# Gated cross-attention with a routed MLP: DVE's order of work inside a tile, the order of the first tiles, and one routing group of four in place of two of two

### Which function is being tuned?

```python
def _L0_xattn_ref(x, context, Wq, Wk, Wv, Wo, bo):
    q = (x @ Wq).reshape(B, S, HEADS, DIM_HEAD).transpose(0, 2, 1, 3)
    k = (context @ Wk).reshape(B, L, HEADS, DIM_HEAD).transpose(0, 2, 1, 3)
    v = (context @ Wv).reshape(B, L, HEADS, DIM_HEAD).transpose(0, 2, 1, 3)
    attn = jax.nn.softmax(jnp.einsum('bhsd,bhld->bhsl', q, k) * scale, axis=-1)
    out = jnp.einsum('bhsl,bhld->bhsd', attn, v)
    return out.transpose(0, 2, 1, 3).reshape(B, S, INNER) @ Wo + bo

def _L0_ffn_ref(hidden_states, Wr, W1, b1, W2, b2):
    router_probs = jax.nn.softmax(x @ Wr, axis=-1)
    expert_idx = jnp.argmax(router_probs, axis=-1)
    p_max = jnp.max(router_probs, axis=-1, keepdims=True)
    ...                       # outs: every expert's gelu(x @ w1 + b1) @ w2 + b2
    next_states = jnp.einsum('te,etd->td', onehot, outs)
    return (p_max * next_states).reshape(b, s, d)

x = x + jnp.tanh(g_xattn[0]) * _L0_xattn_ref(_layernorm(x, axis=-1), ctx_768, ...)
x = x + jnp.tanh(g_ffn[0]) * _L0_ffn_ref(_layernorm(x, axis=-1), ...)
```

### What does the change do?

Four things are moved, and no operation is changed. DVE takes the reciprocals of a tile ahead of the copies to `xnT` and `vw`, and its routing work is spread: maximum and difference ahead of the next head maxima, the marks at the end of the tile's turn, the expert's mark and the count one tile later, the gate at once after the sum that it inverts. POOL inverts the last eight standard deviations one tile earlier. Ahead of the loop, the scores of tile 3, the transposes of tile 1's probabilities and those of the third pair of `x` tiles are put among or behind the values of the heads, and the loops of TensorE and DVE begin with tile 1, with `attend` of tile 0 in it. Tiles 8 to 11 are one group of four, so there are five groups in place of six, and their four scatters are due in POOL's turn of tile 15 and behind it.

```diff
--- before.py
+++ after.py
@@ -45,7 +45,7 @@
     NW = 6
     DROP = float(2 * NTOK)
 
-    GROUPS = ((0, 4), (4, 4), (8, 2), (10, 2), (12, 2), (14, 2))
+    GROUPS = ((0, 4), (4, 4), (8, 4), (12, 2), (14, 2))
 
     PIECES = ((0, 3), (3, 2))
     assert D == P and HPC == 2 and H == 8 and B == 4 and HC * D == 512 and NCH == 5 and TB == 4
@@ -382,7 +382,7 @@
             to_scatter = []
             for t in range(1, T):
                 normalise(t)
-                if t == 2:
+                if t == 1:
                     invert_std1(2, 2 * TB, T)
                 if (g := group_of(t - 2)) is not None:
                     invert_std2(g)
@@ -391,7 +391,8 @@
 
                 for _ in range(min(len(to_scatter), 1 if t < 12 else 2)):
                     scatter(*to_scatter.pop(0))
-            assert not to_scatter
+            for t, g in to_scatter:
+                scatter(t, g)
             g = len(GROUPS) - 2
             scatter(GROUPS[g][0], g)
             invert_std2(g + 1)
@@ -653,21 +654,26 @@
             for h in range(2, 4):
                 values_of_head(h)
             transpose_probs(0)
-            for h in range(4, H):
+            for h in range(4, 6):
                 values_of_head(h)
+            scores(3)
+            for h in range(6, H):
+                values_of_head(h)
+            transpose_probs(1)
             turn_piece(0)
             turn_piece(1)
-
-            for t in range(T):
-                if 2 < t + 2 < T:
+            transpose_x(2)
+
+            for t in range(1, T):
+                if 3 < t + 2 < T:
                     scores(t + 2)
                 if t % 2 == 0 and t // 2 + 2 < NPAIR:
                     transpose_x(t // 2 + 2)
                 if (k := piece_in(t)) is not None:
                     turn_piece(k)
-                if t >= 1:
+                if t >= 2:
                     transpose_probs(t)
-                    attend(t - 1)
+                attend(t - 1)
                 if (g := group_of(t - 3)) is not None:
                     ranks(g)
             ranks(len(GROUPS) - 2)
@@ -888,6 +894,7 @@
             copy_xT(0)
             deviations(0, 0, TB)
             normalise_x(1)
+            statistics(2)
             head_max(0)
             x_logits(0)
             head_max(1)
@@ -906,55 +913,62 @@
             head_max(2)
             deviations(1, TB, 2 * TB)
             x_logits(2)
-            for h in range(2, H):
+            invert_sums(1)
+            for h in range(2, 6):
                 empty_vwT(h)
+            head_max(3)
+            x_logits(3)
+            for h in range(6, H):
+                empty_vwT(h)
+            normalise_x(2)
+            statistics(3)
             piece(0)
             piece(1)
-            invert_sums(1)
-            normalise_x(2)
-
-            for t in range(T):
+            aggregate(2 * TB, T)
+            copy_xT(2)
+
+            for t in range(1, T):
                 if t >= 2:
-                    invert_sums(t)
                     residual(t - 2)
                     residual_stats(t - 2)
                 if (g := group_of(t - 4)) is not None:
                     own_rank(g)
-                    own_place(g)
                     sum_exps(g)
-                    invert_sum(g)
                 if t >= 2:
                     aggregate_x2(t - 2)
-                if t in (0, 1):
-                    statistics(2 + t)
-                if 2 < t + 2 < T:
+                if (g := group_of(t - 4)) is not None:
+                    own_place(g)
+                    invert_sum(g)
+                    gate(g)
+                if (g := group_of(t - 3)) is not None:
+                    mark_expert(g)
+                    count_tokens(g)
+                    scale_logits(g)
+                if (g := group_of(t - 2)) is not None:
+                    max_logit(g)
+                    subtract_max(g)
+                if t % 2 == 1 and (t + 1) // 2 + 2 < NPAIR:
+                    normalise_x((t + 1) // 2 + 2)
+                if 3 < t + 2 < T:
                     head_max(t + 2)
                     if t + 2 == 2 * TB:
                         deviations(2, 2 * TB, T)
                     x_logits(t + 2)
+                if 1 < t + 1 < T:
+                    invert_sums(t + 1)
                 if t % 2 == 0 and t // 2 + 2 < NPAIR:
                     copy_xT(t // 2 + 2)
                 if (k := piece_in(t)) is not None:
                     piece(k)
-                if t == 1:
-                    aggregate(2 * TB, T)
-                if (g := group_of(t - 4)) is not None:
-                    gate(g)
-                if (g := group_of(t - 3)) is not None:
-                    scale_logits(g)
                 if (g := group_of(t - 2)) is not None:
-                    max_logit(g)
-                    subtract_max(g)
                     mark_maxima(g)
                     first_maximum(g)
-                    mark_expert(g)
-                    count_tokens(g)
-                if t % 2 == 1 and (t + 1) // 2 + 2 < NPAIR:
-                    normalise_x((t + 1) // 2 + 2)
 
             g = len(GROUPS) - 1
             residual(T - 2)
             residual_stats(T - 2)
+            mark_expert(g - 1)
+            count_tokens(g - 1)
             scale_logits(g - 1)
             own_rank(g - 1)
             aggregate_x2(T - 2)
```

### What did one profiled run look like?

How to read it: one execution, slowest core, us unless ns; L and a number is a source line. 1 busy time by engine, 2 the same in 40 slices (tenths; PEclk the granted TensorE clock), 3 DMA queues, 4 the chain that set the end, 5 groups by cost and what they waited for, 6 DMA issues and landing times.

```text
span 154.7 us, 3428 instructions
## 1 busy us (share of the span) xinstructions
PE 128.6 (83%) x882; PEld 107.1 (69%) x883; DVE 89.4 (58%) x367; ACT 86.4 (56%) x423; POOL 70.5 (46%) x95
## 2 busy tenths in 40 slices
PE   7998998499997978797845859299999999999900
PEld 2565674398895958686645723099999998999900
DVE  0066865976777884877571889124456554555410
ACT  1264865029997596859783222047667666666500
POOL 6022110309353357666889685002454555555550
PEclk9999999869999999999999987969999999999985
DMA  4897993000000000000101011697657866861100
GB/s 109 194 279 157 242 297 85 2 0 0 0 4 0 0 20 17 17 26 13 39 20 35 22 35 35 153 287 184 194 153 189 266 154 202 239 183 36 40 0 0
DMA packets 15136, 15.21 MB, mean 98 GB/s; under 512 B 3355, under 2 KB 10495, under 8 KB 15120
## 3 DMA queue, kind: packets, MB, share of 16 engines
q1 hardware_dynamic: 12768, 12.62, 30.8%
q0 software_dynamic: 1248, 2.14, 4.0%
q10 hardware_dynamic: 1104, 0.27, 0.8%
HBM read 12.34 MB, written 3.13 MB: 100 GB/s over the span
## 4 chain that ended last, share of the span: by engine, by line
PE 61%; DVE 13%; POOL 10%; issue 9%; DMA 3%; ACT 1%; POOLq 0%; SPq 0%; DVEq 0%
PE bank L693 14%; PE bank L702 13%; PE bank L541 6%; POOL expert_rows L374 5%; PE bank L514 4%; PE bank L516 4%; PE bank L579 4%; PE bank L528 3%; PE bank L613 3%; PE bank L627 3%; POOL probs L357 2%; PE bank L685 2%; PE bank L555 2%; DVE negmax L758 2%; DMA expert_rows<-rows,place_i 2%
## 5 line engine op out<-in xcount | busy, mean ns | idle before, releaser
L433 ACT ACTIVATE probs<-bank,negmax 128x77 f32<-128x77 f32 x128 | 36.5, 414 | 2.4 <-DVE negmax L758 2.4
L404 POOL DMA_INDIRECT out_dram<-eout,token_i x23 | 22.4, 974 | 31.2 <-DVE eout L1051 30.6
L481 ACT ACTIVATE hid<-bank,w_sb 128x128 f32<-128x128 f32 x92 | 26.2, 368 | 14.8 <-PE bank L693 14.8
L357 POOL TENSOR_TENSOR probs<-probs,rsum 128x616 f32<-128x616 f32 x16 | 19.5, 1219 | 28.7 <-DVE rsum L770 28.5
L433 ACT ACTIVATION_READ_ACCUMULATOR probs<-bank,negmax 128x1 f32 x128 | 31.7, 269 | 0.0
L693 PE MATMUL bank<-exT,w_sb 128*128 128x128 f32 x184 | 25.8, 285 | 0.2 <-ACT exT L474 0.2
L702 PE MATMUL bank<-w_sb,hid 128*128 x184 | 24.6, 278 | 0.0
L693 PEld LDWEIGHTS bank<-exT,w_sb 128*128 128x128 f32 x184 | 23.4, 199 | 0.5 <-ACT exT L474 0.3
L702 PEld LDWEIGHTS bank<-w_sb,hid 128*128 128x128 f32 x184 | 22.9, 196 | 0.0
L422 ACT ACTIVATE probsT<-bank 128x512 f32<-128x512 f32 (+1 forms) x32 | 12.5, 452 | 16.6 <-PE bank L529 16.6
L541 PE MATMUL bank<-vw,probsT 128*128 128x136 f32 (+1 forms) x160 | 21.3, 280 | 0.4 <-DVE rows L775 0.4
(11 more groups left out here) (124 smaller groups left out, 178.0 us busy)
## 6 DMA issues: line engine op xcount, KB each, us to landing
w_sb<-in_W1b_dram SPq DMA_DIRECT2D x23, 258.0 KB, 3.2
erows<-expert_rows SPq DMA_DIRECT2D x23, 66.0 KB, 2.9
x_sb<-in_x_dram SPq DMA_DIRECT2D x4, 256.0 KB, 6.9
expert_rows<-pad SPq DMA_DIRECT2D x8, 66.0 KB, 2.8
b_bc<-in_L_ffn_b_dram SPq DMA_DIRECT2D x1, 512.0 KB, 5.4
out_dram<-eout,token_i POOLq DMA_INDIRECT x23, 3.5
wqT<-in_Wq_t_dram ACTq DMA_DIRECT2D x1, 256.0 KB, 4.0
wo_sb<-in_L_xattn_Wo_dram SPq DMA_DIRECT2D x1, 256.0 KB, 7.4
```

The lines of the kernel that those rows point to most:

```text
L357: nc.gpsimd.tensor_tensor(v, v, rsum[:, t % 2, :].unsqueeze(2).to_broadcast([P, H, L]), ALU.mult)\
L404: nc.gpsimd.indirect_dma_start(out_rows, bass.IndirectOffsetOnAxis(token_i[:, k:k + 1], 0), eout[:, k, :], None, bounds_check=NTOK - 1, oo ...
L433: step = nc.scalar.activation(probs[:, s, h * L:(h + 1) * L], src, ACT.Exp, bias=negmax[:, s, h:h + 1], accum_out=exp_sums(t)[:, h:h + 1])
L481: nc.scalar.activation(hid[:, k % 2, c, :], bank[:, 2 + k % 2, c * P:(c + 1) * P], ACT.Gelu, bias=w1_sb[:, k, F + c:F + c + 1]).then_inc(h ...
```

### How fast was the old version?

| | us |
|---|---|
| median of 3 runs | 159.34 |
| lowest to highest | 159.06 to 160.69 |
| profiled execution, its own time | 156.68 |
| its span in the trace | 154.7 |

### What was predicted before the run?

No engine is full in the attention stage; tiles wait on one another in program order. Tile 12's product comes 5 to 6 us earlier; of 5.5 us some 4.4 remain: 159.34 - 4.4, about 155.0 us, range 152.0 to 158.0.

### Faster or slower?

New time over old: 0.958, so faster.

The kernel after takes 151.54 us, median of 10 runs (151.15 to 153.34); the kernel before took 159.2 us, median of 10 beside it (157.56 to 161.16). The ratio is 0.958, 95% interval 0.953 to 0.963. The ratio is taken over the executions within 1.5% of the fastest of their kernel and the medians over all ten, so the ratio stands for about 6.6 us and the medians differ by 7.7. The profiled execution of after took 151.59 us (span 149.8) and that of before 156.68 us (span 154.7), so the two traces differ by 4.9 us where the medians differ by 7.7.

The account below looks back on a forecast made before the run.

Parts of the forecast that it names:

- First tiles: Start of the attention stage: attend of tile 0, at 33.71, comes 2 to 3 us earlier.
- Group ends: Ends of the first two groups: late reciprocals cost about 0.9 us each; an earlier gate gives about 1.3 and 1 us.
- the early reciprocals: Reciprocals of tile 6 wait behind the marks until 48.63, costing TensorE about 0.9 us, and as much at the second group.
- the early gate: First scatter waits 2.65 us for group 0's gate; an earlier gate gives about 1.3 us, about 1 us at group 1.
- POOL behind tile 12: From tile 12's product to the last scatter POOL is nearly full, 22.3 us; the group of four leaves about 1 us idle.
- The sum: Product of tile 12, at 72.86, comes 5 to 6 us earlier; of 5.5 us some 4.4 remain.
- The way to the other side: Strongest case for slower: DVE waits, longer tail, fallen clock; about 161 us if first tiles gain nothing; slower by over 1%: 0.08.
- The wait: Attention stage: reciprocals, now ahead of the copies, make DVE wait for exponentials each tile; no size of its own.
- The longer tail: Behind tile 15: the eight scatters left there lengthen the tail by two of 1.3 us.
- The clock at the start of the expert stage: TensorE's clock falls before the experts begin; no size of its own.

### Why was the prediction right in direction and mechanism, and too small?

**The main cause.** The kernel takes 151.5 us in place of 159.2 because DVE's routing work and the first tiles stand in a better order; the group of four and the earlier reciprocals add nothing that the runs can tell. DVE's new order of the routing work, with the gate ahead of the head maxima and the marks in pieces, is worth 4 to 5 us: with the old order, on the new start, six groups and late reciprocals, the kernel took 155.9 us, and with the new order and six groups 151.3 us. The new order of the first tiles is worth about 3 us: alone on the kernel before it gave 155.9 us against 159.3, and undone in the kernel after it gave 154.8 against 151.5.

By the trace, from the start of tile 0's product on POOL to the start of the product of tile 12 and to the start of the last scatter (us):

| kernel | product of tile 12 | last scatter | clock fell ahead of the last attends |
|---|---|---|---|
| before, first trace | 54.0 | 76.4 | no |
| before, second trace | 53.8 | 78.3 | yes |
| before with the new start | 51.5 | 74.6 | yes |
| the same, gate early | 49.4 | 72.9 | yes |
| the same, marks in pieces | 49.8 | 72.3 | no |
| new start, new order of DVE, six groups | 47.0 | 70.7 | yes |
| after | 47.3 | 70.9 | no |
| after, late reciprocals | 46.5 | 70.2 | no |
| after, old start | 50.2 | 73.8 | no |
| after, routing in one block | 56.5 | 81.4 | earlier |

Where the clock fell, the last scatter came later for that too, so the parts are compared at the product of tile 12. Between the first tiles and that product the clock fell only in the kernel with the routing in one block (0.54 of full speed from 58 to 60 us).

**First tiles: right in size, with one cause that the forecast did not name.** It was forecast that attend of tile 0, at 33.71, would come 2 to 3 us earlier. It came at 30.63, 3.1 us earlier, or 2.8 counted from tile 0's product. With the new start alone the product of tile 12 came 2.5 us earlier, and undoing the start alone put it 2.9 us later. Part of it is the two x tiles that took 1.45 us before and 0.51 after: before, they ran beside POOL's product of tile 1 (27.96 to 29.17) and ended with it; after, they run while POOL is idle. Timeline of POOL before, the products of tiles 0 and 1:

```profile
18.84 1.22 POOL L357 TENSOR_TENSOR probs<-probs,rsum 128x616 f32<-128x616 f32 x1 [5.35 <-DVE rsum L770]
27.96 1.21 POOL L357 TENSOR_TENSOR probs<-probs,rsum 128x616 f32<-128x616 f32 x1 [7.91 <-DVE rsum L770]
```

Another part is TensorE's clock. Before, TensorE stood idle for 2.11 us until 29.31 behind these x tiles, and then its granted clock fell to 1.2 GHz, from about 30.1 to 33.5 us. Views by windows of TensorE from 30 to 34 us (stretch, length, PE busy and instructions, granted clock as a share of full speed, DMA share, GB/s), before and then after:

```profile
30.00:32.00 2.00, 2.00 (x8) 0.52 0.00 0
32.00:34.00 2.00, 2.00 (x13) 0.63 0.00 0
```

```profile
30.00:32.00 2.00, 2.00 (x18) 1.00 0.00 0
32.00:34.00 2.00, 2.00 (x16) 1.00 0.00 0
```

Chain of waits before, three steps in that stretch ahead of the attend of tile 0:

```profile
30.32 1.05 PE bank L516 x2
31.38 1.36 PE bank L555 x6
32.74 0.85 PE bank L528 x4
```

The same steps take 0.53, 0.93 and 0.44 us in the kernel after, so by an estimate from these rows the clock cost 1.4 us ahead of that attend. All three traces with the old start show this fall, and none of the seven with the new start. What the new start is worth at an unchanged clock was not tried. That the forecast of 2 to 3 us was met is in part luck, since it had no term for the clock.

**Group ends: right in sum, wrong in one part.** The forecast gave the early reciprocals 0.9 us at each of two groups, and the early gate 1.3 and 1 us, 4.1 us in all. DVE's new order, on the new start and with six groups, brought the product of tile 12 forward by 4.5 us (51.5 to 47.0). The gate's part held: the gate alone, on the new start, took the step from the product of tile 7 to that of tile 8 from 5.1 to 3.7 us, brought the product of tile 12 forward by 2.1 us, and took the kernel from 155.9 to 153.5 us. The reciprocals' part did not: with them alone put back, the kernel took 151.2 us, no slower than after. What held scores back was the block of marks ahead of the reciprocals, and the marks in pieces free that whether the reciprocals move or not; they alone (with the x tiles, which move with them) brought the product of tile 12 forward by 1.7 us and took the kernel to 153.0 us.

**Why the early reciprocals gain nothing.** They start the product on POOL sooner, and then DVE's marks run beside it. In the kernel after, the mark of the maxima with two operands in SBUF takes 0.97 us from 44.01 and 1.89 us from 57.62, against 0.19 us before, and each ends within 0.06 us of the product beside it (43.72 to 44.94, 58.23 to 59.46). The same mark in the timeline of DVE before, with POOL idle:

```profile
47.33 0.19 DVE L807 SCALAR_TENSOR_TENSOR is_max<-below_max,rev 128x32 f32<-128x32 f32 x1
```

With the reciprocals late, that mark is clear of the product and takes 0.18 us at group 0 and 0.17 at group 1, and only the expert's mark meets it, with 0.56 and 0.68 us in place of 0.16. The residual at 47.74, the product of ranks at 48.27 and a maximum at 48.55, with one operand in SBUF, take no longer beside the product from 47.61 than they do elsewhere: 0.29, 0.18 and 0.15 us. The Trainium skill, SBUF — State Buffer, section Who interferes with whom, says that a DVE instruction with two SBUF inputs contends with a GpSimd instruction that reads SBUF, and it calls the shared pair of ports an exclusive lock. This trace agrees at group 0, with 0.97 us in place of 0.19. At group 1 the mark began at 57.62, ahead of the product, while a scatter ran on POOL (57.14 to 58.20); what held it until the product began is not shown. With the old order of the routing work and the reciprocals still ahead, the same wait fell on the scaling of the logits, and the kernel took 162.4 us, slower than before. What the marks would be worth entirely clear of the products was not tried.

**POOL behind tile 12: right, and a group of four worth nothing.** It was forecast that about 1 us of the gain is lost between the product of tile 12 and the last scatter. The product of tile 12 came 7.0 us earlier and the last scatter 5.7, so 1.3 us were lost. The stretch between the two is 23.6 us in the three traces with a group of four, the clock held and the new order of the routing work (after, late reciprocals, old start), and 22.3 to 22.6 us in the two with six groups and the clock held (the first of before, and the marks alone); in the four with six groups and a fallen clock it is 23.1 to 24.5 us. By these traces the group of four costs about 1 us there, as was forecast, though DVE's order differs among them too. That it keeps the clock from falling is not shown, since it also held in two traces with six groups. In sum it brings nothing: with six groups the kernel took 151.3 us.

**The step that failed: the size.** The sum was 5 to 6 us at tile 12, less 1, off the median of 159.34. Two steps of it were too small. The first is the addition: the terms that it names (2 to 3, twice 0.9, 1.3 and 1) add up to 6.1 to 7.1 us, and it took 5 to 6 without saying what is to be taken off. Counted from tile 0's product, that of tile 12 came 6.7 us earlier, and 7.0 with six groups, near the sum of the terms. Stretch by stretch, with six groups, the start gave 2.5 us, the way up to tile 5 another 1.0 for which the sum had no term, and the two group ends 2.1 and 1.4 where 2.2 and 1.9 were forecast. The second and larger step is the base: the sum came from a trace that is not typical of the kernel before. Its profiled execution took 156.68 us, below all of its other times then known (159.06 to 160.69). From that trace to the one of after the span fell by 4.9 us, close to the 4.4 that were forecast; the rest of the 7.7 us is what the other executions of before had on top. The second trace of the same kernel, at 160.13 us, shows one such part. Views by windows of TensorE, first trace and second trace of before, then after (columns as above):

```profile
80.00:82.00 2.00, 0.00 (x0) 1.00 0.22 72
82.00:84.00 2.00, 1.44 (x13) 1.00 0.00 0
84.00:86.00 2.00, 1.58 (x18) 1.00 0.13 42
```

```profile
80.00:82.00 2.00, 0.00 (x0) 0.97 0.20 65
82.00:84.00 2.00, 1.39 (x7) 0.50 0.02 6
84.00:86.00 2.00, 2.00 (x10) 0.50 0.13 42
```

```profile
72.00:74.00 2.00, 0.76 (x7) 1.00 0.10 34
74.00:76.00 2.00, 1.39 (x12) 1.00 0.02 4
76.00:78.00 2.00, 2.00 (x24) 1.00 0.00 0
```

Chain of waits of the second trace of before, the attends of tiles 13 and 14:

```profile
83.94 2.27 PE bank L541 x10
...
87.47 1.84 PE bank L541 x10
```

In both traces of before TensorE does nothing from 80 to 82 us, while POOL scatters ahead of the product of tile 14. In the first the clock stays at 2.4 GHz; in the second it falls to 1.2 GHz, the attends of tiles 13 and 14 take 2.27 and 1.84 us where one took 1.18, and the last scatter starts at 97.45 in place of 95.20. In the profiled execution of after that gap holds 0.76 us of work and the clock stays. So the gain of the medians (7.7 us) is larger than that of the first pair of traces (4.9): from the second trace of before to after the span falls by 8.5 us.

Most executions of before are slower than its first trace, and most have a lower mean clock. Of 21 others whose mean granted clock is known, six at 0.950 to 0.959 took 156.8 to 157.5 us, as the first trace did (0.950), six at 0.940 to 0.945 took 158.8 to 159.3, and six at 0.930 to 0.936 took 160.0 to 161.3, as the second trace did (0.931). Three more took 160.2 to 160.5 us at 0.948 and 0.949, so the mean clock does not account for all; where the clock fell in an execution without a trace is not known.

**The way to the other side.** The strongest case for a slower kernel, about 161 us, was reciprocals that make DVE wait for the exponentials, a longer tail and a fallen clock. The wait did not come in the kernel after. It came where the gate stands behind the reciprocals, with the routing work in one block: 1.12 us at tile 8, and that kernel took 10.9 us more than after. The longer tail did come: from the product of tile 15 to the last scatter it is 14.2 us after and 11.5 before, but that product came 8.1 us earlier (both counted from tile 0's product). The clock at the start of the expert stage did fall, as it did in both traces of before: the first eight matmuls of the first tile took 2.08 us after, 1.48 and 1.99 us in the two traces of before, so 0.6 us were lost there against the first.

### What carries over to other kernels?

Where engines pass tiles to one another in order, look at what stands ahead of the instruction that another engine is waiting for: here a gate of 0.22 us behind a maximum and a copy, and marks ahead of a reciprocal, were together worth more than half of the gain, 2.1 and 1.7 us when each was moved alone. Moving one of them alone can cost more than it brings, as the early reciprocals did with the old routing order (162.4 us), so undo the parts one at a time. Compare the parts at a point that a fall of the clock has not yet moved. And before a sum is taken off a median, see whether the profiled execution is one of the kernel's usual ones, and whether the terms add up to the sum.

### What did the hardware show that was not expected?

- A DVE instruction with two operands in SBUF that meets a product on POOL ends with that product: 0.97 and 1.89 us for what takes 0.19 us alone. In the ten traces 27 marks, differences and scalings of logits overlap a product, and each ends 0.03 to 0.06 us behind it. A normalisation of x tiles from SBUF to SBUF was held in the same way, 1.45 us for two in place of 0.51.
- The same kernel with the same idle gap of TensorE, 2 us without an instruction, kept the clock at 2.4 GHz in one execution and dropped to 1.2 GHz in another, and the last scatter of the latter came 2.25 us later, its span was 3.6 us longer.
- Idle time of TensorE behind DVE in the first tiles, 2.11 us, was followed in all three traces with the old start by a stretch at 1.2 GHz, which made three steps of the chain 1.4 us longer.
